# A continuous stream of dummy matmuls, and a contraction packed from eight matmuls into two

**Profile.** One profiled execution on the slowest core, in us unless ns is written; L12 is line 12 of the kernel. 1 busy time (PEld: TensorE's weight loads), 2 busy tenths in 40 slices (PEclk: granted clock), 3 DMA queues, 4 the chain that ended last, 5 costly groups with the idle time before them and its releaser, 6 DMA issues.

```text
span 188.3 us, 3123 instructions
## 1 busy us (share of the span) xinstructions
PE 164.9 (88%) x1278; PEld 152.8 (81%) x1278; DVE 75.0 (40%) x185; ACT 77.3 (41%) x192; POOL 106.1 (56%) x110
## 2 busy tenths in 40 slices
PE   6699986029999989969999999699999969999995
PEld 6666656029999889949998999599899949998994
DVE  6885727589423083065209201930910170000001
ACT  2077856052245660156456202855540265552012
POOL 4877877778877777777777777777760000000000
PEclk9999999555558999996999999999999999999999
DMA  5981011100001001010101101110100000000000
GB/s 113 335 260 15 10 16 14 14 14 10 3 14 17 13 12 17 14 14 11 17 14 14 15 13 14 14 17 11 17 14 0 0 5 2 0 3 0 0 3 0
DMA packets 5889, 5.14 MB, mean 27 GB/s; under 512 B 3025, under 2 KB 5201, under 8 KB 5746
## 3 DMA queue, kind: packets, MB, share of 16 engines
q0 software_dynamic: 3328, 1.71, 6.4%
q1 hardware_dynamic: 2546, 3.23, 5.7%
HBM read 4.93 MB, written 0.00 MB: 26 GB/s over the span
## 4 chain that ended last, share of the span: by engine, by line
PE 69%; POOL 14%; ACT 7%; issue 6%; DMA 2%; DVE 1%
PE bank L234 18%; POOL gathered L207 14%; PE bank L259 12%; PE bank L241 12%; ACT xdiag L356 5%; PE bank L261 4%; PE bank L256 4%; PE bank L285 4%; PE bank L219 3%; PE bank L224 3%; PE bank L273 2%; PE bank L269 2%; PE bank L277 2%; DMA gathered<-in_tbl,ids_sb 1%; DMA ids_sb<-in_ids 1%
## 5 line engine op out<-in xcount | busy, mean ns | idle before, releaser
L207 POOL DMA_INDIRECT gathered<-in_tbl,ids_sb x104 | 105.4, 1014 | 33.1 <-issue 31.4
L234 PE MATMUL bank<-xdiag,prodx 128*127 128x108 f32 x256 | 39.4, 302 | 9.9 <-ACT xdiag L356 9.6
L234 PEld LDWEIGHTS bank<-xdiag,prodx 128*127 128x127 f32 x256 | 34.7, 211 | 10.4 <-ACT xdiag L356 10.4
L241 PE MATMUL bank<-xdiag,xy 128*99 128x36 f32 x256 | 28.4, 261 | 0.0
L356 ACT COPY xdiag<-xy 32x288 f32<-32x288 f32 (+2 forms) x64 | 25.0, 390 | 8.1 <-DVE xy L507 7.3
L366 ACT COPY tx<-bank 127x432 f32<-127x432 f32 x32 | 16.6, 518 | 27.9 <-PE bank L234 27.9
L241 PEld LDWEIGHTS bank<-xdiag,xy 128*99 128x99 f32 x256 | 27.9, 183 | 0.0
L224 PE MATMUL bank<-ident 128*128 128x128 f32 x142 | 21.3, 318 | 6.7 <-DVE prodx L520 4.6
L224 PEld LDWEIGHTS bank<-ident 128*128 128x128 f32 x142 | 20.3, 231 | 8.2 <-DVE prodx L520 5.5
L532 DVE TENSOR_SCALAR h1s<-bank,bt 128x128 f32<-128x128 f32 x8 | 2.8, 351 | 59.3 <-PE bank L277 59.0
L259 PE MATMUL bank<-tx,cx 127*128 127x128 f32 x208 | 23.9, 275 | 0.0
(11 more groups left out here) (59 smaller groups left out, 143.5 us busy)
## 6 DMA issues: line engine op xcount, KB each, us to landing
gathered<-in_tbl,ids_sb POOLq DMA_INDIRECT x104, 2.4
tx<-in_L_rec_W SPq DMA_DIRECT2D x1, 1088.0 KB, 9.0
wt<-in_W_top SPq DMA_DIRECT2D x2, 512.0 KB
tx<-in_L_rec_W SPq DMA_DIRECT2D x1, 576.0 KB, 6.3
w1raw<-in_L_rec_W SPq DMA_DIRECT2D x1, 338.0 KB, 3.0
ids_sb<-in_ids SPq DMA_DIRECT2D x1, 52.0 KB, 2.1
dense_t<-in_dense_ctx SPq DMA_DIRECT2D x1, 32.0 KB, 8.9
wt1d<-in_W_top SPq DMA_DIRECT2D x1, 32.0 KB
```

Of the source, the lines that this page charges most:

```text
L207: pool.indirect_dma_start(gathered[:, t, f, :], None, tables[f], bass.IndirectOffsetOnAxis(ids_sb[:, t, f:f + 1], axis=0)).then_inc(gather ...
L234: mx = nc.tensor.matmul(bank[n % 3][0:XR, i * NX:(i + 1) * NX], px[:, s, :], d[:, s, :], start=True, stop=True)
L241: my = nc.tensor.matmul(bank[YB + n % 2][0:YR, i * NY:(i + 1) * NY], x[:, s, NC:XYW], at(d, s * NX + NAB, (J, G), (1, JY)), start=True, st ...
```

**Starting point.**

- time, median of 3 runs: 188.83 us (187.51 to 189.4)
- the profiled execution: 190.09 us, span 188.3 us
- TensorE (PE) busy: 164.9 us, 88%
- VectorE, ScalarE, GpSimd busy: 75.0, 77.3, 106.1 us
- mean granted TensorE clock: 0.927
- `moments` of tiles 0, 1, 2, 3 start at: 41.15, 89.47, 123.23, 157.24 us
- dummies before tiles 0, 1, 2 start at, take: 28.46, 3.07 us; 84.67, 4.80 us; 119.93, 3.17 us (26 records each)
- chain that ended last: PE 69%, POOL 14%, ACT 7%, issue 6%

**Reference program.**

```python
e = jnp.stack([tbl_0[ids[:, 0]], ..., tbl_25[ids[:, 25]]], axis=1)      # 512 x 26 x 32
x1 = jnp.einsum('bik,bjk,hij->bhk', e, e, W1) + b1[None, :, None]
x2 = jnp.einsum('bik,bjk,hij->bhk', x1, e, W2) + b2[None, :, None]
z = jnp.sum(jnp.concatenate([x1, x2], axis=1), axis=-1)                  # 512 x 256
h = jnp.concatenate([z, dense_ctx], axis=1)
h = jnp.maximum(h @ W_top1 + b_top1, 0.0)
h = jnp.maximum(h @ W_top2 + b_top2, 0.0)
y = h @ W_top3
```

**Patch.** The dummies before tile 0 become 54 and those before the later tiles 16, and these are issued right after the tower, with no wait ahead of them. The eight matmuls of 18 useful rows that contract the C pairs into z1 (`zwc` with `ty`) become two of 72 rows: SyncE copies four groups of 18 rows of `ty` under each other into `zq` by an SBUF to SBUF transfer, and VectorE lays the weights out to match in `w1q`. These two matmuls stand behind the 26 matmuls with `cx`. One of ScalarE's three late diagonal copies moves ahead of the hidden layers.

```diff
@@ -54,7 +54,7 @@
     NX, NY = G * J, G * JY
     XG = 4
     XU = Q // XG
-    WARM, WARM_HD, WARM_TILE = 14, 5, 13
+    WARM, WARM_HD, WARM_FIRST, WARM_TILE = 14, 5, 54, 16
     U1 = F
 
     with ExitStack() as ctx:
@@ -81,12 +81,14 @@
         w1both = sb("w1both", [P, F, F])
         w1s = sb("w1s", [P, PAIRS])
         w1sb = sb("w1sb", [P, PAIRS])
+        w1q = sb("w1q", [P, 2, 4 * NAB])
         cw = sb("cw", [P, F, PAIRS])
         cx = sb("cx", [P, F, P])
         cy = sb("cy", [P, NC, P])
         zwx = sb("zwx", [P, P])
         zwy = sb("zwy", [P, P])
-        zwc = sb("zwc", [P, NC, P])
+        zwc = sb("zwc", [P, 2, P])
+        zq = sb("zq", [P, 2, P])
         wt1 = sb("wt1", [P, 2, N1])
         wt1d = sb("wt1d", [ND, N1])
         wt2 = sb("wt2", [P, M1, N2])
@@ -125,7 +127,7 @@
         w1_ready = sem("w1_ready")
         b2_scaled = sem("b2_scaled")
         zeroed = sem("zeroed")
-        zwc_zeroed = sem("zwc_zeroed")
+        packed = sem("packed")
         consts_ready = sem("consts_ready")
         prep_filled = sem("prep_filled")
         prep_out = sem("prep_out")
@@ -150,8 +152,9 @@
 
 
         late = [([w1s[:, 0:XR]], zwx[0:XR, :], XR), ([w1s[:, CZ:CZ + YR]], zwy[0:YR, :], YR)]
+
         for c0 in range(0, NC, 4):
-            late.append(([at(w1s, CPC + c0 + i, (NC, NAB)) for i in range(4)], zwc[0:NAB, c0:c0 + 4, :], NAB))
+            late.append(([w1q[:, c0 // 4, :]], zwc[0:4 * NAB, c0 // 4, :], 4 * NAB))
         EARLY = len(late)
         for j0 in range(0, F, 4):
             n = min(4, F - j0)
@@ -189,6 +192,12 @@
             sp.dma_start(bt2[:, :], b_top2).then_inc(tower_loaded, 16)
             sp.dma_start(b2s[:, 0:1], b2.rearrange("(p o) -> p o", o=1)).then_inc(tower_loaded, 16)
 
+            for t in range(TILES):
+                sp.wait_ge(y_out, XU * (t + 1))
+                if t:
+                    sp.wait_ge(z_done, 2 * t)
+                for b in range(2):
+                    sp.dma_start(zq[0:4 * NAB, b, :], ty[0:NAB, 4 * b:4 * b + 4, :]).then_inc(packed, 16)
             sp.wait_ge(tile_out, TILES)
             sp.dma_start(out.rearrange("(a n) o -> a (n o)", a=1),
                          ys[:, :, :, :].rearrange("a t g s -> a (t g s)")).then_inc(stored, 16)
@@ -252,11 +261,12 @@
                 z1, z2 = bank[Z1][:, 0:P], bank[Z2][:, 0:P]
                 nc.tensor.matmul(z1, zwx[0:XR, :], tx[0:XR, F, :], start=True, stop=False)
                 nc.tensor.matmul(z1, zwy[0:YR, :], ty[0:YR, NC, :], start=False, stop=False)
-                for c in range(NC):
-                    last = nc.tensor.matmul(z1, zwc[0:YR, c, :], ty[0:YR, c, :], start=False, stop=(c == NC - 1))
-                last.then_inc(z_done, 1)
                 for j in range(F):
                     nc.tensor.matmul(z2, cx[0:XR, j, :], tx[0:XR, j, :], start=(j == 0), stop=False)
+                pe.wait_ge(packed, 32 * (t + 1))
+                for b in range(2):
+                    last = nc.tensor.matmul(z1, zwc[0:4 * NAB, b, :], zq[0:4 * NAB, b, :], start=False, stop=(b == 1))
+                last.then_inc(z_done, 1)
                 for c in range(NC):
                     last = nc.tensor.matmul(z2, cy[0:YR, c, :], ty[0:YR, c, :], start=False, stop=(c == NC - 1))
                 last.then_inc(z_done, 1)
@@ -306,15 +316,13 @@
                 nc.tensor.matmul(prep_bank(c)[:, 0:PAIRS], w2t[:, c, :], (w1sb if NA <= c < NAB else w1s)[:, :],
                                  start=True, stop=True).then_inc(prep_filled, 1)
             emptied(pe, U1 - 1)
+            pe.wait_ge(w1_ready, 3)
             warm_up(WARM_HD)
             weight_transposes(0, EARLY)
-            warm_up(WARM_TILE)
+            warm_up(WARM_FIRST)
 
             for t in range(TILES):
 
-                if t:
-                    pe.wait_ge(prod_ready, NP * t + NP - 1)
-                    warm_up(WARM_TILE, H2[1])
                 pe.wait_ge(diag_ready, NP * (t + 1))
                 pe.wait_ge(prod_ready, NP * (t + 1))
                 for n in range(4):
@@ -326,6 +334,8 @@
                             weight_transposes(*LATE_PARTS[n - 1])
                 cin(t)
                 tower(t)
+                if t + 1 < TILES:
+                    warm_up(WARM_TILE, H2[1])
 
         @block.scalar
         def _(act):
@@ -393,7 +403,6 @@
             empty_prep(0, NAB)
             diagonal(0, 0)
             empty_prep(NAB, U1)
-            act.wait_ge(zwc_zeroed, 1)
             empty_prep(U1, U1 + EARLY)
             for n in range(1, NP):
                 diagonal(0, n)
@@ -407,9 +416,11 @@
                 if t == 0:
                     act.wait_ge(tower_loaded, 16 * 7)
                 z_rows(t)
+                if t + 1 < TILES:
+                    diagonal(t + 1, 1)
                 hidden(t)
                 if t + 1 < TILES:
-                    for n in range(1, NP):
+                    for n in range(2, NP):
                         diagonal(t + 1, n)
 
         @block.vector
@@ -445,7 +456,8 @@
             dve.wait_ge(w1_step, 3)
             nc.vector.tensor_copy(at(w1sb, CAB, (NA, NA), (1, NA)),
                                   at(w1both, NA * F, (F, NA), (1, NA))).then_inc(w1_ready, 1)
-            nc.vector.memset(zwc[:, :, :], 0.0).then_inc(zwc_zeroed, 1)
+            nc.vector.tensor_copy(at(w1q, 0, (4 * NAB, 2), (4, NAB), (1, 4)),
+                                  at(w1s, CPC, (4, 2), (NC, NAB), (1, 4))).then_inc(w1_ready, 1)
             constants(1)
             dve.wait_ge(tower_loaded, 16 * 7)
             nc.vector.tensor_scalar(b2s[:, 1:2], b2s[:, 0:1], float(E), None, ALU.mult).then_inc(b2_scaled, 1)
```

**Estimate beforehand.** TensorE and the GpSimd gathers were taken to bound it: tile 3 can't start before 144.5 us, then 29.7 us remain, span 174.2, a gain of 14.1. With 0.8 us added for clock drops: 175.3 us, range 173.2 to 179.0.

**Outcome.** New time over old: 0.931, so faster.

| | before | after |
|---|---|---|
| time, median | 188.94 us (187.51 to 189.4, 4 runs) | 175.67 us (175.25 to 176.22, 4 runs) |
| span of the profiled execution | 188.3 us | 174.4 us |
| mean granted TensorE clock | 0.927 | 0.99 |
| `moments` of tiles 0, 1, 2, 3 start at | 41.15, 89.31, 123.23, 157.24 us | 40.22, 80.51, 111.86, 144.76 us |

The ratio is 0.931, with a 95% interval of 0.925 to 0.937. In this document the ratios leave out executions more than 1.5% above the fastest of their kernel, which takes two out (184.41 and 185.68 us, with the first dummies alone), while the medians keep them.

What follows compares the result with a forecast made beforehand.

Steps and rivals of the forecast that it cites:

- The clock in tile 0: Tile 0's `moments`: dummies keep the clock full, double steps take 1.59 us instead of 3.06; 5.5 us gained by the transposes' end.
- if the clock holds: Tile 0, after the dummies: at full clock the four double steps take 1.59 us each and end at 47.5.
- the additions end at 49.33 whatever the clock: Tile 0, after the four double steps: TensorE waits for VectorE's additions, which end at 49.33 us at either clock.
- Contraction: The contraction matmuls in each tile: six of eight go, 1.79 us becomes 0.45, 1.34 us gained per tile.
- The prediction's 2.5 us for a transfer: The packing transfers: estimated at 2.5 us, hidden under the 5.81 us of the cx matmuls.
- the sum: Whole kernel: tile 3 from 144.5 us, 29.7 us remaining, span 174.2, gain 14.1, plus 0.8 us: 175.3 us predicted.
- Boundaries: Between tiles: dummies start at once instead of after a wait; about 2.6 us gained into tile 1, 1.3 into tiles 2 and 3.
- Tile 3's start: Ahead of tile 3: its last gather begins at 139.02, so it can't start before 144.5 us, against 157.24.
- the prediction's own rule: Ahead of tile 3: matmuls can start 5.45 us after the last gather begins, as in tile 0.
- the prediction's 142.4: Ahead of tile 3: TensorE alone, without the gathers' limit, would reach it at 142.4 us.
- The 0.8 us added for a fall of the clock before gather-bound tiles: Before the gather-bound tiles: short idle times may drop the clock, so 0.8 us is added to the time.

Runs made afterwards that it cites:

- the first dummies alone: The kernel before, with 51 dummies instead of 13 ahead of tile 0 and nothing else changed: 183.64 us, ratio 0.963.

**Why the prediction was right, and which step was not.**

The main cause of the outcome is the granted clock in tile 0. A stream of dummies through the idle time keeps it at 1.00, and a step of `moments` takes 1.6 us instead of 3.06. With that stream alone the kernel took 183.64 us instead of 188.9. The shorter pauses between tiles, added to it, brought 178.38 us, and the packing on top of both 175.67. These medians mix executions in which the clock fell more or less often; between executions at a mean clock of 0.99 the stages are 182.87, 179.15 and 175.67 us, so that by this estimate the stream is worth about 6 us, the pauses 3.7 and the packing 3.5. The order matters: with the stream cut back to 13 dummies and all else changed the kernel took 178.19 us, only 2.5 more.

**The clock in tile 0: right mechanism, one step failed.** The prediction put the dummies' end at 40.5 us (39.93 in the trace), then four fast steps, then VectorE's additions as the next limit. All that is there: TensorE waits 1.73 us for the additions. The step "if the clock holds" failed: behind this wait the clock fell to half for some 3 us. With eight more dummies in this wait the clock stayed at 1.00, and the tile took 38.47 us instead of 40.29. From tile 0 to tile 1 the trace gains 7.87 us; 1.34 of that is the packing and 2.58 the boundary, so 3.95 us are the clock's, where the prediction put down 5.5. Part of the miss was made good: the prediction had the additions end at 49.33 whatever the clock, and they ended at 48.44, as VectorE began them at 39.67 instead of 40.62. The Trainium skill, "TensorE: Matmul & The Clock Gate", section "HAM oscillation — how this bites in real kernels", tells of the same pattern with waits of some 3 to 5 us for a DMA: the clock gate closes in the midst of the work, and the next block starts at the slow rate. The trace agrees in the pattern, with 1.88 us for the group at 51.44 against 1.11; the wait ahead of it was shorter, 1.73 us.

**Contraction: right.** Eight matmuls of 1.79 us became two of 0.45 us, and the transfers cost TensorE nothing: no wait for them shows up in front of the packed matmuls, as the 5.81 us of the cx matmuls run meanwhile. The prediction's 2.5 us for a transfer is in no trace, as none records when one landed; the last was issued at 158.8 us and its matmuls began at 164.53. That not all of the gain reaches the end was in the sum as well, since tile 3's start was taken from the gathers. With the packing undone the span was 177.1 us instead of 174.4, which is 2.7 us and not four times 1.34: 1.45 us ahead of tile 3, which started at 146.21 instead of 144.76, and tile 3's own 1.34.

**Boundaries: right.** Predicted 2.6, 1.3 and 1.3 us. From the tower's last matmul to tile 1's first step it was 6.18 us, and is 3.60 now: 2.58 us gained. TensorE's timeline there, before and after:

```profile
82.75 0.38 PE L292 MATMUL bank<-h2s,wt 128*1 128x128 f32 x2
84.67 4.80 PE L224 MATMUL bank<-ident 128*128 128x128 f32 x26 [1.54 <-DVE prodx L520]
89.31 1.03 PE L234 MATMUL bank<-xdiag,prodx 128*127 128x108 f32 x8
```

```profile
76.53 0.38 PE L302 MATMUL bank<-h2s,wt 128*1 128x128 f32 x2
76.84 3.84 PE L233 MATMUL bank<-ident 128*128 128x128 f32 x32
80.51 1.03 PE L243 MATMUL bank<-xdiag,prodx 128*127 128x108 f32 x8
```

The second gave 1.23 (2.57 less 1.34 of packing); the third vanishes in the gathers' limit. That the dummies alone do it, and not the earlier diagonal copy, is not shown.

**Tile 3's start: the right time for the wrong reason.** The prediction took the last gather plus 5.45 us of latency and work, 144.5. The trace has 144.76. But what sets it is the arrival of tile 3's second part, fields 9 to 17. The last gather began at 139.37 and was waited for by nobody: VectorE came to its fields at 142.76, straight from other work. VectorE handles the second part (5.7 us) before the hidden layer of tile 2, so the part's late arrival delays the tower of tile 2, then the 16 dummies, then tile 3. With the eight gathers behind it left out, TensorE still waited 1.48 us for the hidden layer and tile 3 started 12.08 us after VectorE took up the part, against 12.07 in the changed kernel. With the nine gathers of that part left out the wait was gone, tile 3 started 31.35 us after tile 2 instead of 32.90, and the kernel took 173.74 us. By the prediction's own rule the last gather would have allowed the start at 144.8 (139.37 plus 5.45). That this lies within 0.1 us of where the other limit put it is luck, and it made the sum come out.

**What the sum owed to balance.** TensorE's chain alone, at the 31.35 us that it took from tile 1 to tile 2, would have reached tile 3 at 143.2 us, 0.8 later than the prediction's 142.4. The time is still within 0.4 us, because the start was held to 144.76 anyway. The 0.8 us added for a fall of the clock before gather-bound tiles stood for nothing that happened there (the clock is 1.00 from 56 us on); the fall came in tile 0. Two of the sums are off as well: the terms give 142.5 and not 142.4, and 188.83 less 14.1 plus 0.8 is 175.5 and not 175.3.

The remaining limit, the gathers, is fixed in time only in the rough. In the kernel after two gathers took 3.65 and 3.99 us instead of 0.94 while VectorE ran its additions from 39.67 to 48.44:

```profile
40.02 0.94 POOL L216 DMA_INDIRECT gathered<-in_tbl,ids_sb  x1 [0.30 <-issue]
41.27 3.65 POOL L216 DMA_INDIRECT gathered<-in_tbl,ids_sb  x1 [0.30 <-issue]
45.22 3.99 POOL L216 DMA_INDIRECT gathered<-in_tbl,ids_sb  x1 [0.30 <-issue]
49.52 0.94 POOL L216 DMA_INDIRECT gathered<-in_tbl,ids_sb  x1 [0.30 <-issue]
```

All later gathers stand behind them. That the additions cause it is argued from the times, as no run took them away. The Trainium skill, "SBUF — State Buffer", section "SBUF: two separate sides", says that VectorE, in an instruction with two SBUF inputs, and GpSimd, in one that reads SBUF, take a shared pair of ports exclusively. The trace agrees only in part. The additions have two inputs in SBUF, and a gather of 2.02 us at 21.47 falls into an earlier stretch of them, from 20.56 to 24.45. But VectorE's products also have two inputs in SBUF, and the gathers beside them took 0.94 or 0.95 us as elsewhere:

```profile
133.99 1.66 DVE L527 TENSOR_TENSOR prodx<-xy,xp 128x1440 f32<-128x1440 f32 x1
135.56 2.85 DVE L536 TENSOR_TENSOR xy<-xy,xp 128x2592 f32<-128x2592 f32 x1
134.38 0.95 POOL L216 DMA_INDIRECT gathered<-in_tbl,ids_sb  x1 [0.30 <-issue]
135.63 0.94 POOL L216 DMA_INDIRECT gathered<-in_tbl,ids_sb  x1 [0.30 <-issue]
```

What sets the additions apart stays open.

**What to carry to other kernels.**

When a stream of dummies takes the clock off the critical path, look for the next idle time inside the real work: in four of five traces here a wait of 1.7 us was enough to bring the clock down, and in the changed kernel this cost 1.6 us (40.29 against 38.67). Before counting a gain on one engine, find the earliest time at which the slowest fixed producer lets the last stage start, and follow each of its arrivals through every engine's program order: an early part can bind sooner than the last one, if its consumer stands ahead of work that another engine waits for. Test such a limit by leaving out first the transfers behind the suspected one, and then that one.

**What the runs showed of the hardware.**

A wait of 1.64 to 1.73 us in tile 0 was followed by a half clock in four traces (the changed kernel, the first dummies alone, the packing undone, tile 3's gathers of fields 9 to 17 left out), and not in the one with tile 3's last eight gathers left out, with the same wait of 1.69 us. So such a wait doesn't always cost the clock, which explains a spread of 1.6 us from tile 0 to tile 1 (40.29 against 38.67) between executions of the same instructions. In the kernel before, waits of 1.54 us stood ahead of the dummies of tiles 1, 2 and 3; behind the first these took 4.80 us, behind the other two 3.17.

Where TensorE binds up to tile 3, a fall of the clock goes with a longer time: with the packing undone two executions at a mean clock of 1.00 took 177.7 us and two at 0.99 took 179.05 and 179.25. Where the gathers bind it doesn't: with the wait in tile 0 filled, executions at 1.00 and at 0.99 all took 174.7 to 175.0 us. Where in the span the clock fell is known only for the traced execution of each.

Being busy didn't by itself bring the clock back. In the kernel before, TensorE ran without a pause from 41.15 us on (busy for 10.00 of 10.00 us between 46 and 56, at clock 0.50), and was granted the full clock only between 57 and 58 us, behind the 16 weight transposes. With the first dummies cut to 13 it came between 54 and 56 us, with these transposes at 51.71 to 55.19. After the short fall in the changed kernel it came back in some 3 us. What makes the difference wasn't isolated.
